# A recurrent attention and mixture-of-experts block on eight cores: contiguous x loaded first, two LayerNorm batches, routing by eight-largest, packed down rows, new engine orders

## The chip, the cores and the metric

The kernel runs on all 8 cores of one Trainium2 chip (two dies of four cores). Every core runs the same program on its own inputs and writes its own 128 of the 1024 output rows; no core waits for another. The metric is the device time of the slowest core in microseconds (us). Engines: PE is TensorE, ACT ScalarE, DVE VectorE, POOL GpSimd, SP the queue that issues the DMAs.

## The reference, cut to what matters

```python
x = L0_attn_x                                  # 1 x 1024 x 256
xn = _layernorm(x, axis=-1)
s = attention(xn)                              # below
g = _silu(_L0_ffn_ref(xn, ...))
x = x + s * g
# attention: 8 heads, two causal softmaxes each, D = 16
q, k, v = xn @ Wq, xn @ Wk, xn @ Wv
o = o1 - lam * o2                              # o1, o2: the two softmaxes times v
o = o * rsqrt(mean(o * o, -1) + EPS) * g * (1 - LAMBDA_INIT);  s = o @ Wo
# experts: 16, hidden 176, top 2 of 4 groups by maximum, then top 4 experts; 2 shared ones
scores = sigmoid(xf @ gate_w.T);  sel = scores + expert_bias
w = chosen scores / their sum
h = silu(xf @ w1[e]) * (xf @ w3[e]);  y = sum_e w[e] * h @ w2[e]
z = silu(xf @ sw1) * (xf @ sw3) @ sw2;  ffn = y + z
```

## The kernel before

Core c owns rows c, c+8, ... (the tile `xo_raw`, 128 rows), and computes queries, experts and output for those; keys and values it computes for all 1024 rows (8 token tiles of 128, `xn`). Everything is float32. Where a product is large, both factors are split into a high part (fp32r) and the rest, and `three` (lines 299 to 303) adds three matmuls: high x high, high x low, low x high.

Phases. (1) LayerNorm: BN_STATS per tile (L676), BN_AGGR (L681), +eps (L683), power -0.5 on POOL (L910), a Newton step on DVE (L687, L688, L694), -mean/std (L697), then the even tiles are normalised on DVE (L701) and the odd ones on ACT (L557). Three batches: own rows, tiles 0 to 3, tiles 4 to 7. (2) `x_transposed` (L375) turns four tiles at a time through PSUM; ACT writes xn_hi (L562), DVE xn_lo (L718). (3) `keys` (a half of 512 tokens: 12 matmuls of 512 columns), evicted as k_hi (ACT, L592) and k_lo (DVE, L739); `values_in` r (12 matmuls of 256 columns, evicted by ACT). POOL spreads the queries by head into qb_hi and qb_lo (`set_apart`, L932; four tensors of 128x512 per call of two chunks). (4) Seven attention steps s: blocks of 8, 7, ... keys tiles. `scores s c` (PE), `maxima` (DVE, L761), `exponentials` (ACT, L607), `combine` (DVE, L824, L827, L831: the two softmaxes into one), `transpose` (PE, L468; ACT evicts), later `weighted_sum` (PE, L500). (5) Beside them nine expert units u: unit 0 is the shared pair, unit u the experts 2u-2 and 2u-1. `split_up` (ACT up_hi L637, POOL up_lo L938), `up u e` (PE, two halves of 352 columns), `tanh` (ACT, L568), `hidden` (DVE, L725, L727), `hidden_t` (PE, L477: three transposes of 128, 128 and 96 columns; ACT evicts in two ops, L629, L630), `down` (PE, L486: three matmuls). up_hi and up_lo have two buffers, so ACT's split of unit u waits for up u-2. (6) Routing on DVE: `route_scores`, `route_groups`, `route_experts`, `route_weights`; a rank compares everything with everything (lines 764 to 774), 4x4 for groups and 16x16 for experts. (7) The end: `variance` (PE), power on POOL (L955), `factors`, `spread`, `output`, gate, sum, store.

What sets the order. Each engine works through its own list in order; `steps()` (line 75) writes the four lists at once, and semaphores order engines against each other. SP issues the transfers in the order of lines 309 to 344: xo, early constants, x 0, x 1, Wq, x 2, up_w of unit 0, x 3, Wk, the gate, small vectors, down_w 0, Wv, late constants, then up_w and down_w of the units; slots are five, so unit 5 waits for unit 0. Before all, PE runs `WARM` = 12 matmuls on zeros.

Of the kernel before, what the change touches and what calls it, by code (L numbers as in the profile page):

```python
# [72 lines left out]
def steps():

    order = {"pe": [], "act": [], "dve": [], "pool": []}

    def add(part, *n, on):
        for engine in on.split():
            order[engine].append((part,) + n)

    def up(u, e):
        add("up", u, e, on="pe")
        add("tanh", u, e, on="act")
        add("hidden", u, e, on="dve")

    def split_up(u):
        if u in LOW:
            for kh in range(KH):
                add("split_up", u, kh, on="act")
                add("split_up", u, kh, on=LOW[u][kh])  # L90

    def turned(u):
        add("hidden_t", u, on="pe act")

    def transposed(s, grp):
        if grp < groups(s):
            add("transpose", s, grp, on="pe act")

    def values(r):
        add("values_in", r, on="pe act")  # L100

    def scores(s, c):
        add("scores", s, c, on="pe")
        add("maxima", s, c, on="dve")

    add("route_scores", on="dve")
    add("keys", 0, on="pe act dve")
    add("x_transposed", 1, on="pe act dve")
    for e in range(2):
        add("tanh", 0, e, on="act")  # L110
    add("hidden", 0, 0, on="dve")
    values(0)
    values(1)
    split_up(1)
    add("route_groups", on="dve")
    add("keys", 1, on="pe act dve")
    add("hidden", 0, 1, on="dve")
    add("route_experts", on="dve")
    values(2)
    split_up(2)  # L120
    scores(0, 0)
    add("route_weights", on="dve")
    add("lambda", on="act dve")
    scores(0, 1)
    turned(0)
    add("exponentials", 0, 0, on="act")
    up(1, 0)
    values(3)
    add("exponentials", 0, 1, on="act")
    up(1, 1)  # L130
    add("down", 0, on="pe")
    add("combine", 0, on="dve")
    for s in range(1, STEPS):
        u = s + 1
        scores(s, 0)
        turned(u - 1)
        scores(s, 1)
        if u < UNITS - 1:
            split_up(u + 1)
        if s <= 2:  # L140
            add("set_apart", 0, s - 1, on="pool")
        add("exponentials", s, 0, on="act")
        up(u, 0)
        transposed(s - 1, 0)
        up(u, 1)
        add("exponentials", s, 1, on="act")
        add("down", u - 1, on="pe")
        transposed(s - 1, 1)
        add("combine", s, on="dve")
        if s == STEPS - 2:  # L150
            add("weighted_sum", 0, 0, on="pe")
            add("weighted_sum", 0, 1, on="pe")
            add("heads_out", 0, on="dve")

    last = UNITS - 1
    turned(last - 1)
    transposed(STEPS - 1, 0)
    add("l_eps", on="dve")
    up(last, 0)
    for g in range(2):  # L160
        add("weighted_sum", 1, g, on="pe")
    add("heads_out", 1, on="dve")
    add("squares", on="dve")
    add("variance", on="dve")
    up(last, 1)
    add("variance", on="pe")
    add("down", last - 1, on="pe")
    add("factors", on="dve")
    turned(last)
    add("spread", on="pe dve")  # L170
    add("output", 0, on="pe")
    add("down", last, on="pe")
    add("output", 1, on="pe")
    return order
# [24 lines left out]
def build(nc, xk, xo, wq, wk, wv, wo, gate_t, vecs, early, late, w13, w2ab, w2c, out):  # L199
    ctx = ExitStack()  # L200
    with ctx:  # L201
# [27 lines left out]
        hid = sb("hid", [P, 2, HID])  # L229
# [792 lines left out]
```

## Time and profile before

| | |
|---|---|
| median of 3 runs | 101.44 us (100.8 to 107.1) |
| the profiled execution | 101.54 us |
| its span, slowest core (core 2) | 99.8 us |
| spans of the eight cores | 97.2 to 99.8 us |
| busy on core 2: PE, PE weight load, DVE, ACT, POOL | 82.4, 68.9, 64.1, 49.6, 44.9 us |
| read from HBM by a core | 12.29 MB |

The span runs from the first to the last instruction of a core; the execution's time is a little longer than that. A busy time counts every instruction of the engine; matmuls are pipelined, so their single durations overlap, and steps between starts tell more. In the rows, "idle before" names what ended the engine's idle time.

### The profile page before, as it was taken

Reading aid. Unit: us, or ns where it says so; the run is one execution under the profiler, and the core shown is the slowest. Engines: PE = TensorE matmul, PEld = TensorE weight load, DVE = VectorE, ACT = ScalarE, POOL = GpSimd, SP = SyncE. Lnnn points to the kernel's source line nnn. Section 1 sums busy time; section 2 is a strip of 40 time slices with the busy share of each in tenths; the row PEclk is TensorE's granted clock in tenths of the full one; section 3 lists DMA queues with packets and bytes.
Section 4 is the critical chain, followed back from the end, with each engine's and each line's share of the span. In section 5 each row is a group of like instructions: output and inputs, shape, how many; then the busy total and the mean of one; then the engine's idle time right before and its main releaser. Section 6 shows DMA issues by size and latency. Waiting matters only on the chain.

```text
span 99.8 us, 1779 instructions; the slowest of 8 cores (97.2 to 99.8 us)
## 1 busy us (share of the span) xinstructions
PE 82.4 (83%) x627; PEld 68.9 (69%) x627; DVE 64.1 (64%) x163; ACT 49.6 (50%) x121; POOL 44.9 (45%) x39
## 2 busy tenths in 40 slices
PE   4912489990899999993999999999999999697550
PEld 1301457760899888982898989979898997495430
DVE  0361665599996199996988888593947346554331
ACT  5002052603553865084895986959686098422010
POOL 3400405599300679500497698935739039006000
PEclk9995555999557999999999999999999999999999
DMA  2778999999998200004701924822000000000001
GB/s 63 157 63 187 395 348 319 260 280 345 322 346 305 106 0 0 0 0 117 316 3 7 341 92 77 356 57 88 0 0 7 7 0 0 0 7 0 0 0 56
DMA packets 5624, 12.53 MB, mean 126 GB/s; under 512 B 912, under 2 KB 2288, under 8 KB 5616
## 3 DMA queue, kind: packets, MB, share of 16 engines
q1 hardware_dynamic: 5616, 12.43, 40.3%
q8 instruction: 5, 0.08, 0.3%
q14 instruction: 3, 0.02, 0.1%
HBM read 12.29 MB, written 0.13 MB: 125 GB/s over the span
## 4 chain that ended last, share of the span: by engine, by line
PE 49%; DVE 18%; DMA 10%; issue 9%; POOL 3%; ACT 3%; SPq 3%; POOLq 2%; ACTq 0%
DMA up_w<-w 10%; PE ps L301 9%; PE ps L302 9%; PE ps L303 9%; PE ps L486 8%; PE ps L375 4%; POOL up_lo L938 3%; PE ps L468 3%; PE ps L357 3%; DVE negmax L761 2%; PE ps L477 2%; DVE rank_a L773 2%; PE ps L500 2%; POOLq L201 2%; DVE xn_lo L718 1%
## 5 line engine op out<-in xcount | busy, mean ns | idle before, releaser
L938 POOL TENSOR_TENSOR up_lo<-up_w,up_hi 128x704 fp32r<-128x704 f32 x16 | 27.3, 1727 | 26.9 <-ACT up_hi L637 26.9
L607 ACT ACTIVATE probs<-ps,negmax 128x1024 f32<-128x1024 f32 (+7 forms) x16 | 11.8, 741 | 3.0 <-DVE negmax L761 3.0
L486 PE MATMUL ps<-down_w,hid_t 128*128 128x256 f32 (+1 forms) x54 | 13.2, 380 | 0.0
L761 DVE TENSOR_REDUCE negmax<-ps 128x1 f32<-128x1024 f32 (+7 forms) x16 | 11.7, 751 | 2.2 <-PE ps L440 2.1
L725 DVE SCALAR_TENSOR_TENSOR th<-th,ps 128x176 f32<-128x176 f32 x18 | 6.0, 336 | 8.9 <-ACT th L568 8.7
L637 ACT ACTIVATE up_hi<-up_w 128x704 fp32r<-128x704 f32 x16 | 11.7, 785 | 0.0
L301 PE MATMUL ps<-up_hi,xo_hi 128*128 128x352 f32 x32 | 11.6, 363 | 0.0
L486 PEld LDWEIGHTS ps<-down_w,hid_t 128*128 128x128 f32 (+1 forms) x54 | 10.0, 190 | 1.0
L302 PE MATMUL ps<-up_lo,xo_hi 128*128 128x352 f32 x32 | 10.3, 323 | 0.0
L303 PE MATMUL ps<-up_hi,xo_lo 128*128 128x352 f32 x32 | 10.3, 322 | 0.0
L629 ACT ACTIVATE hid_t<-ps 128x256 f32<-128x256 f32 x9 | 3.5, 385 | 12.0 <-PE ps L477 12.0
L301 PE MATMUL ps<-k_hi,qb_hi 128*128 128x512 f32 (+3 forms) x24 | 9.4, 391 | 0.0
L302 PE MATMUL ps<-k_lo,qb_hi 128*128 128x512 f32 (+3 forms) x24 | 8.3, 345 | 0.0
L303 PE MATMUL ps<-k_hi,qb_lo 128*128 128x512 f32 (+3 forms) x24 | 8.3, 345 | 0.0
L831 DVE SCALAR_TENSOR_TENSOR probs<-probs,coef 128x1024 f32<-128x1024 f32 (+7 forms) x8 | 7.5, 949 | 0.2
L727 DVE SCALAR_TENSOR_TENSOR hid<-th,route,ps 128x176 f32<-128x176 f32 x16 | 6.4, 398 | 0.6
L676 DVE BATCH_NORM_STATS2 stats<-probs 128x6 f32<-128x256 f32 x8 | 3.0, 418 | 5.8 <-DMA probs<-xk 5.8
L568 ACT ACTIVATE th<-ps 128x176 f32<-128x176 f32 x18 | 5.6, 317 | 2.2 <-PE ps L303 2.1
L910 POOL TENSOR_TENSOR ln_t<-ln_t,power 128x4 f32<-128x4 f32 (+1 forms) x3 | 2.6, 865 | 8.8 <-DVE ln_t L683 8.8
L468 PE MATMUL ps<-c_early,probs 128*128 128x128 f32 x36 | 5.8, 273 | 0.9 <-DVE probs L831 0.9
L301 PEld LDWEIGHTS ps<-up_hi,xo_hi 128*128 128x128 f32 x32 | 6.1, 191 | 0.0
L302 PEld LDWEIGHTS ps<-up_lo,xo_hi 128*128 128x128 f32 x32 | 6.1, 190 | 0.0
(125 smaller groups left out, 185.9 us busy)
## 6 DMA issues: line engine op xcount, KB each, us to landing
up_w<-w SPq DMA_DIRECT2D x9, 704.0 KB, 10.3
down_w<-w2ab SPq DMA_DIRECT2D x9, 256.0 KB, 5.9
probs<-xk SPq DMA_DIRECT2D x4, 256.0 KB, 8.2
down_w<-w2c SPq DMA_DIRECT2D x9, 96.0 KB, 7.2
wraw<-wq SPq DMA_DIRECT2D x1, 256.0 KB, 8.6
wraw<-wk SPq DMA_DIRECT2D x1, 256.0 KB, 9.1
wraw<-wv SPq DMA_DIRECT2D x1, 256.0 KB, 7.7
wraw<-wo SPq DMA_DIRECT2D x1, 256.0 KB, 12.3
```

Source lines behind the costliest of these rows:

```text
L301: nc.tensor.matmul(out_ps, a_hi, b_hi, start=first, stop=False)
L302: nc.tensor.matmul(out_ps, a_hi, b_lo, start=False, stop=False)
L303: return nc.tensor.matmul(out_ps, a_lo, b_hi, start=False, stop=last)
L468: last = nc.tensor.transpose(bank(B_T, P, j % 4 * P), probs[:, s % 2, 0, j * P:(j + 1) * P], ident)
L486: last = nc.tensor.matmul(bank(B_ACC, E), hid_t[0:m, u % 2, n], down_w[0:m, u % SLOTS, n], start=u == 0 and n == 0, stop=u == UNITS - 1 an ...
L607: last = nc.scalar.activation(probs[:, s % 2, c, first * P:first * P + w], ps[:, base:base + w], ACT.Exp, bias=negmax[:, a, c:c + 1], accu ...
L637: nc.scalar.activation(up_hi[:, u % 2, kh], up_w[:, u % SLOTS, kh], ACT.Copy).then_inc(s_uphi, 1)
L725: link(nc.vector.scalar_tensor_tensor(th[:, e], th[:, e], 1.0, bank(B_UP + e, INTER), ALU.add, ALU.mult))
L727: nc.vector.scalar_tensor_tensor(hid[:, u % 2, e * INTER:(e + 1) * INTER], th[:, e], weight, bank(B_UP + e, INTER, INTER), ALU.mult, ALU.m ...
L761: last = nc.vector.tensor_reduce(negmax[:, a, c:c + 1], ps[:, base:base + (a + 1) * P], axis=X, op=ALU.max, negate=True)
L831: last = nc.vector.scalar_tensor_tensor(p1, p2, coef[:, a, 1:2], p1, ALU.mult, ALU.add)
L938: pool.tensor_tensor(out=up_lo[:, u % 2, kh], in0=up_w[:, u % SLOTS, kh], in1=up_hi[:, u % 2, kh].bitcast(F32), op=ALU.subtract).then_inc( ...
```

## The change

Eight parts.

1. x reaches each core as four contiguous blocks of two token tiles (`xk[n]`), before as a slice of a 128 x 8 x 256 array whose rows lie 8 KB apart. SP issues x 0, x 1, early, xo, Wk, x 2, x 3, Wq, gate, vectors, then up_w 0, Wv, down_w 0 and the rest.
2. LayerNorm has two batches: tiles 0 to 3 with the own rows, and tiles 4 to 7. wk_lo moves from POOL to DVE.
3. Both transposes of x use the same two PSUM banks, so the second waits for the evictions of the first; the keys are summed as hi x hi, lo x hi, hi x lo, so that each starts as its part is there.
4. Routing: DVE's eight-largest and match-replace in place of the ranks. `tops` is filled with -BIG once.
5. The hidden rows of four units stand in one ring of 1408 rows, cut into 11 chunks of 128; `down` and `hidden_t` take 2, 3, 3, 3, 2, 3, 3, 3 and, for the last unit, 2 chunks and 96 rows: 25 in all where there were 27. One transfer per unit brings the down weights, one eviction per unit the transposes. `hidden` waits for the ring, not for two buffers.
6. `WARM` is 34.
7. The late constants lose their 16x16 table (130 KB to 2 KB) and come after unit 2.
8. The four lists are written out and differ in every engine: among others, unit 0's up and the logits stand behind keys 0; scores 1 0 to 2 0 are spread between ups, values and transposes; up 5 0, 6 0 and 7 0 come earlier; the variance stands before up 8 1; the last down stands before the output.

The core of the diff:

```diff
-WARM = 12
+RING = 4
+LAST = HID - 2 * P
+WARM = 34
...
+ORDER = {
+    "pe": listed("""
+        x_transposed 0, own, queries, keys 0, x_transposed 1, up 0 0, logits, up 0 1, keys 1, values_in 0, values_in 1, scores 0 0, scores 0 1,
+        values_in 2, hidden_t 0, up 1 0, scores 1 0, up 1 1, values_in 3, scores 1 1, transpose 0 0, scores 2 0, up 2 0, down 0, transpose 0 1,
...
+    "dve": listed("""
...
+        route_scores, keys 1, route_groups, hidden 0 1, maxima 0 0, route_experts, maxima 0 1, route_weights, maxima 1 0, combine 0, hidden 1 0,
...
-            sp.dma_start(xo_raw[:, :], xo).then_inc(d_xo, 16)
-            sp.dma_start(c_early[:, :], early).then_inc(d_early, 16)
             def tokens(n):
-                sp.dma_start(xn[:, 2 * n:2 * n + 2], xk[:, 2 * n:2 * n + 2]).then_inc(d_x[n], 16)
+                sp.dma_start(xn[:, 2 * n:2 * n + 2], xk[n]).then_inc(d_x[n], 16)
 
             tokens(0)
             tokens(1)
+            sp.dma_start(c_early[:, :], early).then_inc(d_early, 16)
+            sp.dma_start(xo_raw[:, :], xo).then_inc(d_xo, 16)
+            sp.dma_start(wraw[:, 1], wk).then_inc(d_wk, 16)
+            tokens(2)
+            tokens(3)
             sp.dma_start(wraw[:, 0], wq).then_inc(d_wq, 16)
...
-                for n, m in enumerate(TILES):
-                    last = nc.tensor.transpose(ps[0:m, B_T * BANK + n * P:B_T * BANK + (n + 1) * P], hid[:, u % 2, n * P:n * P + m], ident)
+                for n, (c, m) in enumerate(chunks(u)):
+                    last = nc.tensor.transpose(ps[0:m, B_T * BANK + n * P:B_T * BANK + (n + 1) * P], hid[:, c * P:c * P + m], ident)
...
+            def wk_parts():
+                dve.wait_ge(s_wkhi, 1)
+                nc.vector.tensor_tensor(wk_lo[:, :, :], wraw[:, 1], wk_hi[:, :, :].bitcast(F32), ALU.subtract).then_inc(s_wklo, 1)
...
+                link(nc.vector.max(g_top[:, 0:8], gm))
+                link(nc.vector.match_replace(found[:, 0:12], g_top.rearrange("p (n o) -> p n o", o=8)[:, :, 0:TOPG], gm, BIG))
+                link(nc.vector.tensor_scalar(pen, found[:, 0:GROUPS], BIG, -BIG, ALU.is_lt, ALU.mult))
+                link(nc.vector.tensor_tensor(masked[:, 8:8 + EXPERTS].rearrange("p (a e) -> p a e", e=PER_GROUP), biased,
+                                             pen.rearrange("p (a o) -> p a o", o=1).to_broadcast([P, GROUPS, PER_GROUP]), ALU.add))
...
-                rank(sel, masked, EXPERTS)
-                link(nc.vector.tensor_scalar(sel, sel, float(TOPK), None, ALU.is_lt))
+
+                link(nc.vector.max(e_top[:, 0:8], masked))
+                link(nc.vector.match_replace(found, e_top.rearrange("p (n o) -> p n o", o=8)[:, :, 0:TOPK], masked, BIG))
+                link(nc.vector.scalar_tensor_tensor(weight_of, found[:, 8:8 + EXPERTS], BIG, sig, ALU.is_ge, ALU.mult))
```

TensorE's list after the warm-up, before (names: c_early is the identity, probs the token tiles, xo_n the own rows, wraw the raw Wq, gw the gate):

```order
L407 MATMUL ps<-c_early,xo_n 128x128 x2
L414 MATMUL ps<-xo_t,wraw 128x128 x4
L357 MATMUL ps<-up_w,xo_t 128x352 x2
L375 MATMUL ps<-c_early,probs 128x128 x8
L357 MATMUL ps<-up_w,xo_t 128x352 x2
L396 MATMUL ps<-gw,xo_t 128x16 x2
L301 MATMUL ps<-xn_hi,wk_hi 128x512
```

The same place of TensorE's list in the changed kernel:

```order
L333 MATMUL ps<-c_early,probs 128x128 x8
L375 MATMUL ps<-c_early,xo_n 128x128 x2
L384 MATMUL ps<-xo_t,wraw 128x128 x4
L348 MATMUL ps<-xn_hi,wk_hi 128x512 x2
L352 MATMUL ps<-xn_hi,wk_lo 128x512 x2
L356 MATMUL ps<-xn_lo,wk_hi 128x512 x2
```

The token transposes moved ahead of the own rows, and both halves of unit 0's up and the logits (L357, L396) moved behind the keys.

VectorE's list between the second half of the keys and the first row maxima (negmax), before:

```order
L739 TENSOR_TENSOR k_lo<-ps,k_hi 128x512 x2
L725 SCALAR_TENSOR_TENSOR th<-th,ps 128x176
L727 SCALAR_TENSOR_TENSOR hid<-th,ps 128x176
L770 TENSOR_TENSOR rank_a<-route 128x256
L771 TENSOR_TENSOR rank_b<-route 128x256
L772 TENSOR_TENSOR rank_b<-rank_b,c_late 128x256
L773 TENSOR_TENSOR rank_a<-rank_a,rank_b 128x256
L774 TENSOR_REDUCE route<-rank_a 128x16
L804 TENSOR_SCALAR route<-route 128x16
L761 TENSOR_REDUCE negmax<-ps 128x1
```

The same place of VectorE's list in the changed kernel:

```order
L687 TENSOR_TENSOR k_lo<-ps,k_hi 128x512 x2
L728 MAX tops<-tops 128x8
L729 MATCH_REPLACE tops<-tops 128x12
L730 TENSOR_SCALAR route<-tops 128x4
L731 TENSOR_TENSOR tops<-route 128x16
L673 SCALAR_TENSOR_TENSOR th<-th,ps 128x176
L675 SCALAR_TENSOR_TENSOR hid<-th,ps 128x176
L709 TENSOR_REDUCE negmax<-ps 128x1
L736 MAX tops<-tops 128x8
L737 MATCH_REPLACE tops<-tops 128x24
```

The choice of groups moved behind the second half of the keys, and the choice of experts moved behind the first maxima.

## Rows read from the trace of the kernel before

**Rows 1.** the page's granted TensorE clock in tenths, 40 slices of 2.5 us

```profile
PEclk9995555999557999999999999999999999999999
```

**Rows 2.** stretches: length; PE, PEld, DVE, ACT, POOL busy; clock, DMA, GB/s

```profile
22.40:25.20 2.80, 0.01 (x1) 0.01 (x1) 2.77 (x4) 1.17 (x4) 2.80 (x4) 0.87 1.03 340
...
24.60:31.20 6.60, 6.01 (x28) 5.98 (x29) 6.24 (x21) 3.66 (x10) 1.13 (x2) 0.50 1.00 331
...
42.50:47.00 4.50, 2.91 (x16) 2.20 (x15) 3.45 (x13) 3.31 (x7) 0.00 (x0) 1.00 0.17 37
...
47.00:84.50 37.50, 37.45 (x355) 33.59 (x355) 26.80 (x58) 28.18 (x74) 24.75 (x16) 1.00 0.27 93
...
84.50:86.20 1.70, 0.82 (x7) 0.57 (x7) 1.59 (x7) 0.55 (x2) 0.17 (x1) 1.00 0.00 0
```

**Rows 3.** timeline of the start: start, duration, engine, line, idle before

```profile
2.90 0.43 DVE L676 BATCH_NORM_STATS2 stats<-xo_raw 128x6 f32<-128x256 f32 x1 [2.90 <-DMA xo_raw<-xo]
...
5.68 0.75 DVE L676 BATCH_NORM_STATS2 stats<-probs 128x6 f32<-128x256 f32 x2 [1.94 <-DMA probs<-xk]
...
9.68 0.75 DVE L676 BATCH_NORM_STATS2 stats<-probs 128x6 f32<-128x256 f32 x2 [2.36 <-DMA probs<-xk]
...
13.17 0.73 DVE L701 TENSOR_SCALAR probs<-probs,mv,ln_t 128x256 f32<-128x256 f32 x2
...
16.14 1.78 PE L375 MATMUL ps<-c_early,probs 128*128 128x128 f32 x8
...
19.42 0.47 PE L301 MATMUL ps<-xn_hi,wk_hi 128*128 128x512 f32 x1
```

**Rows 4.** timeline, a Newton step early and late, POOL beside the late

```profile
12.69 0.16 DVE L688 SCALAR_TENSOR_TENSOR ln_t<-ln_t 128x4 f32<-128x4 f32 x1
...
20.98 0.98 DVE L688 SCALAR_TENSOR_TENSOR ln_t<-ln_t 128x4 f32<-128x4 f32 x1
...
21.91 1.06 POOL L932 TENSOR_TENSOR qb_lo<-q_lo,c_early 128x512 fp32r<-128x512 f32 x1
```

**Rows 5.** stretches of 1 us at the start, columns as in Rows 2

```profile
7.00:8.00 1.00, 0.53 (x2) 0.29 (x2) 0.33 (x1) 0.00 (x0) 0.00 (x0) 0.70 0.84 61
...
9.00:10.00 1.00, 0.00 (x0) 0.00 (x0) 0.32 (x1) 0.00 (x0) 0.00 (x0) 0.50 1.00 320
```

**Rows 6.** timeline, the warm-up matmuls of core 2, then those of core 1

```profile
1.32 4.07 PE L402 MATMUL ps<-zeros 128*128 128x512 bf16 x12 [1.32 <-POOL zeros L912]
...
1.32 5.30 PE L402 MATMUL ps<-zeros 128*128 128x512 bf16 x12 [1.32 <-POOL zeros L912]
```

**Rows 7.** chain and timeline: down, its transposes, half of unit 0

```profile
51.17 1.30 PE ps L486 x6
...
54.03 0.34 PE ps L477 x3
...
17.76 1.35 PE L357 MATMUL ps<-up_w,xo_t 128*128 128x352 f32 x4
```

**Rows 8.** timeline, two 16-wide DVE ops of the routing

```profile
40.11 1.11 DVE L804 TENSOR_SCALAR route<-route 128x16 f32<-128x16 f32 x1
...
42.99 0.23 DVE L811 TENSOR_SCALAR route<-route 128x16 f32<-128x16 f32 x1
```

**Rows 9.** waits; timeline of DVE and POOL around combine 1

```profile
POOL up_lo L938 <- ACT up_hi L637: 26.9, 8, 7.6
...
52.83 0.27 DVE L827 TENSOR_SCALAR coef<-coef,sums,lam_t 128x1 f32<-128x1 f32 x1
...
53.13 2.01 DVE L831 SCALAR_TENSOR_TENSOR probs<-probs,coef 128x896 f32<-128x896 f32 x1
...
52.13 1.05 POOL L932 TENSOR_TENSOR qb_hi<-q_hi,c_early 128x512 fp32r<-128x512 f32 x1
```

**Rows 10.** timeline of the end

```profile
90.22 1.64 POOL L955 TENSOR_TENSOR fac<-fac,power 128x8 f32<-128x8 f32 x1 [5.55 <-DVE fac L849]
...
95.82 0.39 ACT L660 ACTIVATE gate_th<-ps 128x256 f32<-128x256 f32 x1 [3.57 <-PE ps L486]
```

More of the change, by code:

```diff
@@ L65, in placed, with chunks, stat @@
         first += a + 1
+def chunks(u):
+    first = u // RING * RING * HID
+    a, b = ((v * HID - first) // P for v in (u, u + 1))
+    if u == UNITS - 1:
+        return [(a, P), (a + 1, P), (a + 2, LAST)]
+    return [(c, P) for c in range(a, b)]
+W2_AT = [sum(len(chunks(v)) for v in range(u)) * P * E for u in range(UNITS)]
+def stat(i):
+    return i if i < OWN else i + 1
 def groups(s):
     return 2 if BLOCKS[s][0] >= 4 else 1
[L73 to L174, printed above, removed]
@@ L228, in build @@
         th = sb("th", [P, 2, INTER])
[L229 removed]
+        hid = sb("hid", [P, RING * HID])
         hid_t = sb("hid_t", [P, 2, 3, P])
@@ L526, in output @@
                 nc.tensor.matmul(bank(1, E), o_n[:, g], wraw[:, 3, g], start=g == 0, stop=g == 1).then_inc(s_so, 1)
+            parts = {"keys": keys, "x_transposed": x_transposed, "own": own, "queries": queries, "logits": logits, "scores": scores,
+                     "values_in": values_in, "transpose": transpose, "up": up, "hidden_t": hidden_t, "down": down, "weighted_sum": weighted_sum,
+                     "variance": variance, "spread": spread, "output": output}
             for part, *n in ORDER["pe"]:
-                if part == "keys":
-                    keys(*n)
-                elif part == "x_transposed":
-                    x_transposed(*n)
-                elif part == "scores":
-                    scores(*n)
-                elif part == "values_in":
-                    values_in(*n)
-                elif part == "transpose":
-                    transpose(*n)
-                elif part == "up":
-                    up(*n)
-                elif part == "hidden_t":
-                    hidden_t(*n)
-                elif part == "down":
-                    down(*n)
-                elif part == "weighted_sum":
-                    weighted_sum(*n)
-                elif part == "variance":
-                    variance()
-                elif part == "spread":
-                    spread()
-                elif part == "output":
-                    output(*n)
@@ L713, in _ @@
-            variances(5, 4)
+                nc.vector.scalar_tensor_tensor(ln_t[:, 3, first:first + tiles], mv[:, first:first + tiles, 0], -1.0, root,
+                                               ALU.mult, ALU.mult).then_inc(s_rstd, 1)
+                for i in (4 * batch, 4 * batch + 2):
+                    f = stat(i)
+                    nc.vector.tensor_scalar(xn[:, i], xn[:, i], mv[:, f, 0:1], ln_t[:, 1, f:f + 1], ALU.subtract, ALU.mult).then_inc(s_xn_v, 1)
+                if batch == 0:
+                    nc.vector.tensor_scalar(xo_n[:, :], xo_raw[:, :], mv[:, OWN, 0:1], ln_t[:, 1, OWN:OWN + 1], ALU.subtract, ALU.mult).then_inc(s_own, 1)
```

358 lines of the change are left out of this document (166 added, 192 removed).

## The prediction

> **What bounds the kernel now.** Times are those of the profiled execution, whose slowest core, core 2, spans 99.8 us; the execution itself took 101.54 us, so 1.74 us lie around the span, and it sits 0.1 us above the median of the three runs, 101.44 us. Read first the page's line of TensorE's granted clock, slice by slice [rows 1]: from the fourteenth slice to the end it stands at 0.9 or more, and in the first third it falls to 0.5 (1.2 GHz) twice. Then cut that into stretches [rows 2]. From 47.0 to 84.5 us TensorE is busy 37.45 of 37.50 us at clock 1.00: there nothing but less TensorE work helps. The loss stands elsewhere: 2.8 us without any matmul at 22.4, clock 0.50 from 24.6 to 31.2, 1.6 us idle between 42.5 and 47, 0.9 us at 84.5. The timeline of the start [rows 3] says why the first keys matmul runs only at 19.42: the own rows of x let DVE go at 2.90, the first pair of token tiles at 5.68, the second at 9.68, and the transposes of x start only at 16.14. The hole at 22.4 is a small-instruction problem on DVE: a step on 128x4 numbers takes 0.16 us at 12.69 but 0.98 us at 20.98, while POOL builds the query blocks in ops of 1.06 us back to back [rows 4]. So four of them and the normalising of x after them hold the second half of x.
>
> **The change, part by part.** The yardstick is one sum: first keys matmul at 19.4, the heads' variance matmul ends at 89.9 (70.5 us later), then 9.9 us to the end.
>
> *Start.* x comes first, and each of its four pieces is one contiguous block. Today 780 KB (x 0 and 1, early, xo: 512+140+128) are complete near 9 us, since the core moves only 61 GB/s in the eighth microsecond and 320 GB/s in the tenth microsecond [rows 5]. At 320 or more throughout, starting at 2, the same bytes are there by 4.5; I take 5.0. From landing to normalised tokens the old batch needs 9.68 to 13.90, 4.2 us [rows 3, 4]; the new one has a fifth tile and wk_lo (now on DVE, about 0.6) in it: 5.0+4.2+0.8 = 10.0. The 34 warm-up matmuls cover that: 12 take 4.07 us on core 2, of which the last six run at the double rate, and 5.30 on core 1 (0.43 each at 1.2 GHz, 0.21 at 2.4) [rows 6]. 34 then end at 1.3+6x0.43+28x0.21 = 9.8 on the one and, with 12 slow and 22 quick, at 1.3+5.2+4.7 = 11.2 on the other (never raised: 15.9, the upper bound). The slowest core is now one of the latter. Behind: eight transposes 0.9 (half of the 1.78 they take at 1.2 GHz [rows 3]), own 0.2, three ScalarE evictions of about 0.4, 0.4 and 0.6 and two handovers: 2.5 us. Keys start at 13.8, near 12.4 on quick cores, instead of 19.4. A queue point: Wq now sits behind all of x and Wk, and up_w behind it; 2.6 MB at 320 GB/s are there by 10, before TensorE asks at about 17. Cost nothing; were the rate as poor as today, 13.6.
>
> *The body.* Of the 70.5 us I take away the 2.8 idle; 2.8 of the 6.0 us at half clock from 25.2; 1.6 and 0.9 idle [rows 2]. Left 62.4. Shared unit 0's up and the logits move behind the keys: two halves of 1.2 (one took 1.35 partly at half clock) and 0.4 [rows 7], +2.8. Packing the down rows saves two chunks of 27: a unit's six down pieces cost 1.30 and its three transposes 0.34 [rows 7], so 2x(0.43+0.11) = -1.1, one of ScalarE's two evictions per unit too, which hides beside TensorE. The last up half moves behind the variance matmul: six of 0.16, -1.0. Body 63.1.
>
> *New waits.* Routing drops ten rank ops, five of them 256 wide, for two eight-largest and two match ops on 12 and 24 numbers. No row has these; the bounds are a 16-wide op running free, 0.23, and the same held up, 1.11 [rows 8]; I take 0.3, since by size they are nearest to the first. But POOL, which today waits 26.9 us for ScalarE's up_hi [rows 9], is fed early: wv_lo from 18.5, then four query ops, xo_lo, split 1, query ops, split 2, back to back to about 38. DVE ops with two SBUF inputs, or a tensor_scalar on a tile, wait for the POOL op that runs: 0.98 for 0.16 [rows 4], 1.11 for 0.23 [rows 8]. Behind each wait the maxima, behind them the exponentials, and TensorE in order. Walking the new order with these durations: route_groups holds maxima 0 0 by two splits of 1.7, so scores 1 0 starts 2.0 late; route_weights and combine 0 (which like combine 1 in the old trace, 2.01 for about 1.1 [rows 9], may stand behind a POOL op) make transpose 0 0 another 2.4 late. Later ones fit, with margins of about 0.5 us before up 7 and up 8 (ScalarE's split waits for the up two units earlier); 0.5 for these. Sum 4.9. Bounds: 1.5 if POOL and DVE miss each other, 10 if every such op waits a full 1.7.
>
> The Trainium skill (SBUF — State Buffer, section "SBUF: two separate sides") states this as a lock of the shared port pair held for a whole instruction, whoever starts first; by it the 0.98 us rows are no accident, and it speaks against feeding POOL early. By that rule alone every two-input op would wait, which is the upper bound of 10; the trace agrees in most rows, yet a 128x1 tensor_scalar beside a running POOL op took its usual 0.27 [rows 9].
>
> *End.* After the variance matmul: POOL's power done 2.0 later (90.22+1.64), Newton and f_rep to 2.85, spread 3.3, meanwhile up 8 1, down 7 and hidden_t 8 fill 2.6. The last down now stands ahead of the output: 3.3+1.3 = 4.6, gate, two products and store 4.0 (95.8 to 99.8) [rows 10]. 8.6 instead of 9.9.
>
> **Sum:** 13.8+63.1+4.9+8.6 = 90.4; +1.74 = 92.1 us. TensorE stays the bound.
>
> **Rivals.**
> *x is no quicker* (the slow seconds are those of the start, not of the layout). For: core 2's rate rises at 9 us though two more strided pieces follow [rows 5]. Against: xo, whose rows are contiguous, was there at 2.90 [rows 3]. With today's bytes per microsecond xo comes at 8.3, keys at 15, and TensorE idles behind the warm-up, so that transposes, queries and the keys (some 2.5 us of work) run at 1.2 GHz: +1.2+2.5 = 95.8 us.
> [...]
> *The clock falls again* where TensorE waits between transposes and keys, or in the new holes. After 2.8 us without a matmul it stood at 0.50 for 6.6 us [rows 2], price 2.8: 94.9 us.
> *POOL holds DVE* (the other side). If DVE's blocked ops take over as the bound: some 12 on the path (5 in routing, 7 combines) at a full 1.7 are 20 us instead of 4.9, 107 us. From 12.2 us of stalls on it is no gain above 2%, from 16.3 slower by 2%. Against: from step 3 on POOL must again wait for up.
> *It doesn't do what it says*: were the first third hidden behind a later bound, the time would stay 101; but TensorE has no slack after 47.
>
> **How the numbers follow.** My forecast 0.57; x no quicker 0.20; clock 0.14; POOL holds DVE or the gain hidden 0.09, of which 0.03 slower by 2%. 2% is about what a measurement of this kernel can tell from no change. So faster 0.91, same 0.06, slower 0.03. The range goes from stalls of 1.5 with the quick cores' start (13.8 to 12.4: 92.1-3.4-1.4 = 87.3, taken as 87.5) to the first rival with some more stalls, 97.5. I give 92.1.
>
> **What would show it.** Right: keys at 12 to 14 us, clock 1.00 from 4 us on, POOL without holes from 18 to 38, two waits of TensorE of about 2 us before scores 1 0 and transpose 0 0, then no idle until the variance, 8.6 us after it. Wrong: x landing at 9 us; clock 0.5 after 12; eight-largest or match ops near 1 us with POOL idle; holes before up 7 0 or up 8 0.

## The result, and the profile after

The changed kernel takes 90.31 us (median of 4 runs, 90.11 to 91.2) where the kernel before took 101.69 beside it (median of 4, 100.8 to 107.1). The ratio is 0.895, with a 95% interval of 0.883 to 0.906: faster. The forecast was 92.1, with a range of 87.5 to 97.5.

In the profiled execution (90.17 us) the slowest core is core 5, with a span of 88.4 us, 1.8 less than the whole. First the page's slices, which answer to [rows 1]:

```profile
PE   4999989999999999999999998699999979999950
...
POOL 3025004009999991998608968008867087007000
PEclk9999999999999999999999999999999999999999
...
GB/s 4 323 91 273 293 285 363 301 320 328 290 297 351 282 38 0 0 7 0 103 396 94 389 31 4 319 227 124 0 0 0 7 0 0 7 0 0 0 0 59
```

TensorE's granted clock never falls, and POOL is full from the tenth slice, 20 us, to 42 us but for one slice at 34. Next the same core in four stretches: warm-up, to the first keys matmul, to the end of the variance matmul, the end. The columns are those of [rows 2].

```profile
1.30:11.70 10.40, 10.38 (x36) 4.14 (x36) 4.43 (x19) 1.94 (x4) 1.70 (x3) 1.00 0.78 230
11.70:14.30 2.60, 2.13 (x20) 1.77 (x18) 2.38 (x12) 1.85 (x6) 0.24 (x1) 1.00 0.97 303
14.30:79.40 65.10, 63.20 (x568) 55.67 (x567) 51.33 (x115) 43.47 (x102) 40.00 (x27) 1.00 0.42 140
79.40:88.40 9.00, 5.64 (x27) 4.11 (x26) 3.45 (x11) 1.25 (x4) 1.64 (x1) 1.00 0.04 15
```

TensorE works 63.20 of the 65.10 us in the middle. Its list of waits says where the rest is: 1.8 us in two waits for the combine, the longer of them 1.0 us. (The waits for `zeros` and `xo_t` lie before the keys, the one for `f_rep` at the end.)

```profile
PE ps L434 <- DVE probs L764: 1.8, 2, 1.0
PE ps L369 <- POOL zeros L815: 1.3, 1, 1.3
PE ps L384 <- ACT xo_t L518: 0.5, 1, 0.5
PE ps L485 <- DVE f_rep L789: 0.2, 1, 0.2
```

The timeline of the start, on VectorE and then on TensorE, answers to [rows 3]:

```profile
3.96 1.50 DVE L616 BATCH_NORM_STATS2 stats<-probs 128x6 f32<-128x256 f32 x4 [2.98 <-DMA probs<-xk]
6.25 0.43 DVE L621 BATCH_NORM_STATS2 stats<-xo_raw 128x6 f32<-128x256 f32 x1 [0.79 <-DMA xo_raw<-xo]
...
9.71 0.69 DVE L650 TENSOR_TENSOR wk_lo<-wraw,wk_hi 128x512 fp32r<-128x512 f32 x1 [2.35 <-ACT wk_hi L510]
10.32 0.16 DVE L631 TENSOR_TENSOR ln_t<-ln_t 128x5 f32<-128x5 f32 x1
```

```profile
1.31 10.41 PE L369 MATMUL ps<-zeros 128*128 128x512 bf16 x34 [1.31 <-POOL zeros L815]
11.57 1.13 PE L333 MATMUL ps<-c_early,probs 128*128 128x128 f32 x8
...
14.30 0.84 PE L348 MATMUL ps<-xn_hi,wk_hi 128*128 128x512 f32 x2
```

The first four tiles of x are there at 3.96 instead of 5.68 and 9.68. VectorE later stands 2.35 us for Wk, which the warm-up (to 11.7) hides on this core.

One core is a poor measure of the start, since loads land up to some microseconds apart from core to core. So for this table, and for each experiment, three distances were read from the timelines of all eight cores, and the median taken: *start* to the first keys matmul, *body* from there to the first variance matmul, *end* from there to the last instruction. All are medians in us, each of one profiled execution; "ratio" is of the times, against the kernel before on the same chip. Some executions, such as the one of 107.1 us, are longer, with some cores at a lower clock than the others, so the ratios leave them out, and the profile of a_wk_dve is of a mild case of that kind (its core 2 starts at 14.5 and has a clock of 0.981).

| kernel | start | body | end | ratio (95%) |
|---|---|---|---|---|
| before | 18.8 (17.7 to 19.4) | 69.1 | 10.4 | 1 |
| changed | 13.8 (13.4 to 14.3) | 64.5 | 9.6 | 0.895 (0.883 to 0.906) |
| a_strided | 15.9 (14.5 to 18.8) | 64.5 | 9.6 | 0.931 (0.916 to 0.945) |
| a_sp_old | 20.3 | 65.3 | 9.6 | 0.960 (0.955 to 0.964) |
| a_warm12 | 15.3 | 64.9 | 9.6 | 0.909 (0.902 to 0.916) |
| b_warm34 | 17.8 | 69.1 | 10.9 | 0.987 (0.982 to 0.992) |
| a_rank | 14.0 | 72.5 | 9.6 | 0.976 (0.966 to 0.985) |
| b_match | 19.4 | 66.5 | 10.9 | 0.987 (0.977 to 0.997) |
| a_body_old | 14.0 | 64.2 | 10.4 | 0.908 (0.901 to 0.914) |
| b_pack | 18.7 | 68.5 | 10.4 | 1.001 (0.996 to 1.006) |
| a_swap3 | 14.0 | 64.2 | 9.7 | 0.893 (0.888 to 0.899) |
| a_wk_late | 13.5 | 65.6 | 9.7 | 0.902 (0.892 to 0.912) |
| a_wk_dve | 13.2 (12.6 to 14.5) | 64.8 | 9.6 | 0.887 (0.880 to 0.894) |
| a_best | 13.2 | 65.7 | 9.6 | 0.899 (0.891 to 0.906) |

So the change takes 5.0 us from the start, 4.6 from the body and 0.8 from the end. (The slowest cores, 99.8 and 88.4 us, differ by 11.4, a little more than the medians.) Names with a are built on the changed kernel, with b on the kernel before. In the changed kernel the body is the same on all cores within 0.1 us (64.47 to 64.56): what differs between its cores lies before the keys. Parts 2, 3 and 7 of the change (two LayerNorm batches, the shared banks and the order of the key sums, the smaller constants) were not run by themselves; their share of the 5.0 us of start is not known.

### The profile page after: what moved, and what is told of

The parts are those of the page before. It is cut to its first block, busy times and chain, and to the rows that moved or that the text cites. A ratio compares the mean times of both kernels' runs of the same rounds, so it can differ in the third digit from the quotient of the medians.

```text
span 88.4 us, 1776 instructions; the slowest of 8 cores (87.5 to 88.4 us)
## 1 busy us (share of the span) xinstructions
PE 81.4 (92%) x643; PEld 65.7 (74%) x643; DVE 61.7 (70%) x154; ACT 49.1 (56%) x113; POOL 44.4 (50%) x37
## 4 chain that ended last, share of the span: by engine, by line
PE 80%; DVE 9%; issue 4%; ACT 3%; POOL 1%; ACTq 0%; DVEq 0%; POOLq 0%
PE ps L252 12%; PE ps L369 12%; PE ps L253 11%; PE ps L254 11%; PE ps L452 9%; PE ps L434 4%; DVE probs L764 3%; PE ps L310 3%; PE ps L443 2%; PE ps L348 2%; PE ps L333 2%; PE ps L352 2%; PE ps L356 2%; PE ps L466 2%; ACT probs L558 2%
## 5 line engine op out<-in xcount | busy, mean ns | idle before, releaser
L835 POOL TENSOR_TENSOR up_lo<-up_w,up_hi 128x704 fp32r<-128x704 f32 x16 | 29.2, 1833 | 15.2 <-ACT up_hi L591 15.2
L591 ACT ACTIVATE up_hi<-up_w 128x704 fp32r<-128x704 f32 x16 | 12.8, 797 | 1.6 <-PE ps L254 1.6
L452 PE MATMUL ps<-down_w,hid_t 128*128 128x256 f32 (+1 forms) x50 | 12.6, 385 | 0.0
L369 PE MATMUL ps<-zeros 128*128 128x512 bf16 x34 | 10.4, 482 | 1.3 <-POOL zeros L815 1.3
L764 DVE SCALAR_TENSOR_TENSOR probs<-probs,coef 128x1024 f32<-128x1024 f32 (+7 forms) x8 | 10.5, 1322 | 0.2
L253 PE MATMUL ps<-up_lo,xo_hi 128*128 128x352 f32 x32 | 10.3, 323 | 0.0
L254 PE MATMUL ps<-up_hi,xo_lo 128*128 128x352 f32 x32 | 10.3, 322 | 0.0
L452 PEld LDWEIGHTS ps<-down_w,hid_t 128*128 128x128 f32 (+1 forms) x50 | 8.9, 190 | 1.1 <-ACT hid_t L583 0.2
L369 PEld LDWEIGHTS ps<-zeros 128*128 128x128 bf16 x34 | 4.0, 119 | 7.3 <-issue 3.8
L252 PE MATMUL ps<-k_hi,qb_hi 128*128 128x512 f32 (+3 forms) x24 | 8.9, 372 | 0.0
L581 ACT ACTIVATE hid_t<-ps 128x384 f32<-128x384 f32 (+1 forms) x9 | 4.1, 456 | 3.7 <-PE ps L443 3.6
```

The costliest lines, as they stand in the source:

```text
L252: nc.tensor.matmul(out_ps, a_hi, b_hi, start=first, stop=False)
L253: nc.tensor.matmul(out_ps, a_hi, b_lo, start=False, stop=False)
L254: return nc.tensor.matmul(out_ps, a_lo, b_hi, start=False, stop=last)
L369: nc.tensor.matmul(bank(3), zeros[:, 0:P], zeros[:, :], start=True, stop=True)
L452: last = nc.tensor.matmul(bank(B_ACC, E), hid_t[0:m, u % 2, n], down_w[0:m, u % SLOTS, n], start=u == 0 and n == 0, stop=m == LAST)
L591: nc.scalar.activation(up_hi[:, u % 2, kh], up_w[:, u % SLOTS, kh], ACT.Copy).then_inc(s_uphi, 1)
```

## Experiments on the start

**x laid out as before (a_strided).**

```diff
-                sp.dma_start(xn[:, 2 * n:2 * n + 2], xk[n]).then_inc(d_x[n], 16)
+                sp.dma_start(xn[:, 2 * n:2 * n + 2], xk[:, 2 * n:2 * n + 2]).then_inc(d_x[n], 16)
...
-        "xk": lay(x.reshape(NT // 2, 2, P, E).transpose(0, 2, 1, 3)),
+        "xk": lay(x.reshape(NT, P, E).transpose(1, 0, 2)),
```

> The changed kernel with x laid out as before (each partition's rows of all tiles together, so that a piece has a pitch of 8 KB), order of the transfers as changed. Theory A (the slow seconds belong to the start of the program, not to the layout: the changed kernel moves 130, 113 and 117 GB/s in 4 to 7 us with contiguous x too): no difference, 90.3 us within 0.5, x 0 and 1 landing at 3 to 4 us. Theory B (contiguous blocks are what brought x early, as my sum had it): x 0 and 1 land 2 to 4 us later, keys start 2 to 4 us later, 92 to 94 us.

Theory B holds: 2.0 us later in the median, and 18.8 against 14.3 on the slowest core; the ratio rises from 0.895 to 0.931. The body and the end don't change. Its slowest core, core 1, on VectorE, then in stretches of 1 us (columns as before):

```profile
4.29 0.75 DVE L616 BATCH_NORM_STATS2 stats<-probs 128x6 f32<-128x256 f32 x2 [3.31 <-DMA probs<-xk]
9.54 0.75 DVE L616 BATCH_NORM_STATS2 stats<-probs 128x6 f32<-128x256 f32 x2 [4.50 <-DMA probs<-xk]
```

```profile
4.00:5.00 1.00, 1.00 (x5) 0.33 (x4) 0.71 (x2) 0.00 (x0) 0.00 (x0) 1.00 1.11 31
5.00:6.00 1.00, 1.00 (x6) 0.43 (x5) 0.04 (x1) 0.00 (x0) 0.00 (x0) 1.00 0.26 27
6.00:7.00 1.00, 1.00 (x6) 0.49 (x5) 0.00 (x0) 0.00 (x0) 0.00 (x0) 1.00 1.17 80
```

The second pair of tiles lands at 9.5 instead of 4. But the slow microseconds don't go away with contiguous blocks. The changed kernel on its core 5:

```profile
3.00:4.00 1.00, 1.00 (x4) 0.45 (x3) 0.04 (x1) 0.00 (x0) 0.00 (x0) 1.00 1.08 367
4.00:5.00 1.00, 1.00 (x4) 0.30 (x3) 1.00 (x3) 0.00 (x0) 0.00 (x1) 1.00 0.64 130
5.00:6.00 1.00, 1.00 (x4) 0.32 (x3) 0.46 (x2) 0.00 (x0) 0.52 (x2) 1.00 0.52 113
6.00:7.00 1.00, 1.00 (x4) 0.44 (x3) 0.71 (x5) 0.00 (x0) 0.00 (x0) 1.00 0.53 117
```

Over 4 to 8 us the changed kernel moves 152 to 216 GB/s per core, the strided one 56 to 93 on four cores and 209 to 244 on the other four. Contiguous x is through before the slow stretch (2 to 4 us: 257 to 309 GB/s against 123 to 163), and with the pitch of 8 KB half the cores are caught in it far worse. What makes the stretch slow is not shown. The next run, with x contiguous as well but xo and the early constants ahead of it, is slow earlier: 126 to 184 GB/s over 2 to 4 us, and 219 to 272 on all cores over 4 to 8. So it is not tied to 4 to 8 us after the start; in both kernels it lies about where the constants and xo travel, and no run separates these transfers from the moment at which they run.

**The old order of the transfers (a_sp_old).**

```diff
+            sp.dma_start(xo_raw[:, :], xo).then_inc(d_xo, 16)
+            sp.dma_start(c_early[:, :], early).then_inc(d_early, 16)
             tokens(0)
             tokens(1)
-            sp.dma_start(c_early[:, :], early).then_inc(d_early, 16)
-            sp.dma_start(xo_raw[:, :], xo).then_inc(d_xo, 16)
-            sp.dma_start(wraw[:, 1], wk).then_inc(d_wk, 16)
+            sp.dma_start(wraw[:, 0], wq).then_inc(d_wq, 16)
             tokens(2)
...
+            tokens(3)
+            sp.dma_start(wraw[:, 1], wk).then_inc(d_wk, 16)
+            sp.dma_start(gw[:, :, :], gate_t).then_inc(d_gate, 16)
```

> The changed kernel with the old order of the transfers (own rows and constants first, then x 0 and 1, Wq, x 2, up of unit 0, x 3, Wk), x contiguous. Theory A (order is what counts): DVE's one stream now stands at Wk's parts until Wk lands, about 9 to 10 us of bytes later than x (2.6 MB at 320 GB/s), so keys start near 18 instead of 14.5, 93 to 95 us, and some of the start at 1.2 GHz. Theory B (the layout of x is what counts, and Wk has slack): keys at 15 or earlier, 91 us.

Theory A, and more than it gave: the start is 6.5 us later, later even than in the kernel before (18.8), and the ratio is 0.960. VectorE on core 3:

```profile
14.00 0.69 DVE L650 TENSOR_TENSOR wk_lo<-wraw,wk_hi 128x512 fp32r<-128x512 f32 x1 [4.98 <-ACT wk_hi L510]
```

VectorE's new order puts Wk's low part ahead of the Newton steps of all tokens, so x waits 5 us for Wk. The new order of engines needs the new order of loads. What the order of loads is worth under the old order of engines was not run.

**The warm-up, shorter in the changed kernel and longer in the old one (a_warm12, b_warm34).**

```diff
-WARM = 34
+WARM = 12
```

> The changed kernel with 12 warm-up matmuls instead of 34. Theory A (the long warm-up only keeps the clock up; it is also the last to end before the transposes on the slowest core, at 11.7 us): TensorE idle from about 6 to 10.5, transposes start 1 us earlier, but the granted clock is 0.5 over transposes, queries and part of the keys, as over 24.6 to 31.2 in the kernel before: keys start near 14.5 all the same and the time is 2 to 3.5 us longer, 92.5 to 94. Theory B (the warm-up does nothing but hold TensorE's queue): 0.5 to 1 us shorter.

> The kernel before with 34 warm-up matmuls instead of 12. There the warm-up ends near 12 and the transposes of x wait for DVE until 16.1, then comes the hole of 2.8 us at 22.4 after which the clock stood at 0.50 for 6.6 us. Theory A (the long warm-up pays only where the tokens follow it without a hole): at most 1 to 1.5 us shorter (transposes, queries and first keys at 2.4 GHz), the fall of the clock after 24.6 stays; 100 to 101.5 us. Theory B (warm-up is the larger part of the gain at the start): 4 us or more shorter, 97.5 or less.

Both go theory A's way. In the changed kernel 12 matmuls cost 1.5 us of start, where theory A had the keys no later, and 1.4% (0.909 against 0.895, whose intervals just overlap). The stretches on its slowest core show the price:

```profile
4.00:10.00 6.00, 1.44 (x7) 0.40 (x5) 3.31 (x15) 0.63 (x1) 1.70 (x3) 0.79 0.87 214
10.00:16.00 6.00, 4.70 (x20) 4.24 (x21) 4.68 (x18) 2.95 (x7) 1.01 (x1) 0.50 0.99 319
16.00:22.00 6.00, 6.00 (x29) 4.84 (x28) 4.01 (x12) 4.04 (x9) 0.00 (x0) 0.85 0.96 305
```

After 5.4 us without a matmul the clock stands at 0.50 (1.2 GHz) over transposes, queries and the first keys; the eight transposes take 1.94 us instead of 1.13. In the kernel before, 34 matmuls bring 1.0 us of start and 1.3%, and the clock falls later all the same, behind its hole at 22 (0.73 over 22 to 26 us on core 2): of the gain of the whole change the long warm-up is a small part.

**Wk's split behind the first normalising (a_wk_late, a_wk_dve).** The profile of the changed kernel had shown VectorE waiting 2.35 us for Wk with x ready. a_wk_late moves the split on both engines, a_wk_dve only VectorE's part; both have 28 warm-up matmuls. (The lists' lines are cut behind their first entries.)

```diff
 "act":
-        wk_parts, normalise 0, own,
+        normalise 0, wk_parts, own,
 "dve":
-        wk_parts, normalise 0, moments 1,
+        normalise 0, wk_parts, moments 1,
```

> The changed kernel with Wk's split moved behind the first normalising on ScalarE and VectorE, and 28 warm-up matmuls. In the profile VectorE stands idle 2.35 us for Wk with the power already there, and starts its Newton steps at 10.3; the slowest core is held by the warm-up to 11.7. Theory A (Wk's wait and the end of the warm-up are together what holds the start): transposes at about 9.8, Wk's low part ready by 11.5 before the keys ask, keys start at 13.0 to 13.4 instead of 14.5, 89.2 us (1 us shorter). Theory B (Wk lands too late for both orders, or the shorter warm-up lets the clock fall): 90.3 or more, keys at 14.3 or later.

> The changed kernel with Wk's low part behind the first normalising on VectorE only (ScalarE makes the high part first, as in the changed kernel), and 28 warm-up matmuls. With both engines' parts moved, keys started 0.4 us earlier at best and TensorE then waited 0.43 us for the low part of x, because VectorE waited 0.71 us for ScalarE's late high part. Theory A (that was the whole loss): no such wait, keys at 13.0 to 13.9 and 64.8 us of body behind them, 0.5 us shorter than the changed kernel, 89.8. Theory B (the shorter warm-up or VectorE's later second batch costs what is won): 90.3 or more, body over 65.3.

With both moved, ScalarE makes Wk's high part only after its share of the normalising, and everything on VectorE behind it is late. TensorE in the profile of a_wk_late, core 4:

```profile
15.66 1.10 PE L356 MATMUL ps<-xn_lo,wk_hi 128*128 128x512 f32 x2 [0.43 <-DVE xn_lo L666]
```

The start is 0.4 earlier, the body 1.1 longer: besides the 0.43 us of wait these two matmuls take 1.10 instead of the 0.62 of the changed kernel. The keys start as theory A had it, the time is theory B's. With VectorE's part alone moved the start is 0.7 earlier and the body 0.3 longer, as theory A had it. Its ratio, 0.887, is the lowest here, but its interval (0.880 to 0.894) overlaps that of the changed kernel (0.883 to 0.906): a gain of 0.4 us is what the medians of one profile say, and no more is shown. How much of the earlier start comes from the 28 warm-up matmuls is open too, since on five cores of the changed kernel the 34 are the last thing to end before the transposes.

## Experiments on the body

**The old routing by ranks in the changed kernel (a_rank), the new routing in the old one (b_match).** The edit of a_rank, at its core; it also loads the old constants (130 KB) ahead of unit 0's down rows, and VectorE doesn't wait for them. b_match is its reverse in the kernel before.

```diff
...
-                link(nc.vector.max(e_top[:, 0:8], masked))
-                link(nc.vector.match_replace(found, e_top.rearrange("p (n o) -> p n o", o=8)[:, :, 0:TOPK], masked, BIG))
-                link(nc.vector.scalar_tensor_tensor(weight_of, found[:, 8:8 + EXPERTS], BIG, sig, ALU.is_ge, ALU.mult))
+                rank(sel, masked, EXPERTS)
+                link(nc.vector.tensor_scalar(sel, sel, float(TOPK), None, ALU.is_lt))
...
```

> The changed kernel with the old routing by ranks (4x4 and 16x16 comparisons: ten small and wide VectorE ops in place of two eight-largest and two match ops), and the constants for it loaded before unit 0's down rows. Theory A (VectorE's routing stands ahead of maxima 0 0 and 0 1 while POOL runs without a hole, so each op added is a wait for POOL, some of them 1 us and more): VectorE 4 to 7 us busier between 22 and 32, scores 1 0 waits, 2 to 4 us longer, 92.5 to 94. Theory B (there is slack there: TensorE did not wait at all between 28 and 50): less than 1 us.

> The kernel before with the new routing alone (eight-largest and match in place of the ranks), its ops where the rank ops stood. Theory A (the rank ops beside a running POOL hold the maxima, as in the changed kernel with the old routing, where TensorE stood 5.4 us in four waits and then ran at 1.2 GHz): VectorE 5 us less busy, the 1.6 us idle at 42.5 to 47 go, 1.5 to 2.5 us shorter, 99 to 100. Theory B (in the kernel before POOL waits for ScalarE and the ranks have slack; the routing pays only with the early front): within 0.7 us of before.

In a_rank this is the largest effect of all, and at least twice what theory A gave: the body grows by 8.0 us, the ratio goes to 0.976, and most of the gain is lost. VectorE beside POOL in a_rank, on core 2:

```profile
25.00 0.77 DVE L720 TENSOR_TENSOR rank_b<-route 128x16 f32<-128x16 f32 x1
25.81 1.63 DVE L721 TENSOR_TENSOR rank_b<-rank_b,c_late 128x16 f32<-128x16 f32 x1
27.47 1.63 DVE L722 TENSOR_TENSOR rank_a<-rank_a,rank_b 128x16 f32<-128x16 f32 x1
...
40.58 2.60 DVE L780 SCALAR_TENSOR_TENSOR probs<-probs,coef 128x1024 f32<-128x1024 f32 x1
```

```profile
25.70 3.37 POOL L851 TENSOR_TENSOR up_lo<-up_w,up_hi 128x704 fp32r<-128x704 f32 x2
...
40.42 1.69 POOL L851 TENSOR_TENSOR up_lo<-up_w,up_hi 128x704 fp32r<-128x704 f32 x1 [3.29 <-ACT up_hi L593]
```

Ops on 16 numbers last as long as a POOL split. In the kernel before the same op on 16 numbers runs beside an idle POOL:

```profile
30.39 0.17 DVE L772 TENSOR_TENSOR rank_b<-rank_b,c_late 128x16 f32<-128x16 f32 x1
```

All nine ops of the choice of groups take 1.7 us there (30.10 to 31.80) and 6.7 in a_rank (24.80 to 31.54). What follows on TensorE in a_rank, first the waits, then two stretches:

```profile
32.34 0.44 PE L445 MATMUL ps<-c_early,hid 128*128 128x128 f32 x2 [1.50 <-DVE hid L676]
34.72 0.50 PE L254 MATMUL ps<-k_hi,qb_hi 128*128 128x512 f32 x1 [0.96 <-ACT probs L560]
39.71 0.50 PE L254 MATMUL ps<-k_hi,qb_hi 128*128 128x512 f32 x1 [1.00 <-ACT probs L560]
43.24 1.12 PE L436 MATMUL ps<-c_early,probs 128*128 128x128 f32 x4 [1.96 <-DVE probs L780]
```

```profile
30.00:45.00 15.00, 9.57 (x54) 7.98 (x53) 14.45 (x26) 7.19 (x15) 7.39 (x6) 0.91 0.07 31
45.00:50.00 5.00, 5.00 (x21) 4.52 (x20) 2.96 (x6) 1.49 (x3) 1.76 (x2) 0.59 0.01 3
```

5.4 us of waits, with scores 1 0 and transpose 0 0 among them, and then a clock of 0.59 over 5 us, by estimate 2.0 us more (5 x 0.41). In the kernel before, the same exchange (b_match) shortens the body by 2.7 us (its wait of 1.6 at 46.9 goes) but the time by only 1.3%, which is theory A in kind. So the routing is worth 8 us of body in the changed kernel, where POOL runs from 19 to 32 us with one hole of 0.2 us (core 3), and a third of that in the kernel before, where POOL is idle from 26 to 33 (core 2). The nine ops show how POOL brings this about; that it is all of the difference is not isolated, since the two kernels differ in the order of every engine.

In the changed kernel the same stretch of VectorE, on the quick core 3:

```profile
24.27 0.16 DVE L728 MAX8 tops<-tops 128x8 f32<-128x12 f32 x1
24.47 0.09 DVE L729 MATCH_VALUE_LOAD tops<-tops 128x8 f32 x1
24.55 0.15 DVE L729 MATCH_REPLACE8 tops<-tops 128x12 f32<-128x12 f32 x1
24.73 0.47 DVE L730 TENSOR_SCALAR route<-tops 128x4 f32<-128x4 f32 x1
25.24 1.63 DVE L731 TENSOR_TENSOR tops<-route 128x16 f32<-128x16 f32 x1
...
31.14 1.35 DVE L744 TENSOR_SCALAR route<-route 128x16 f32<-128x16 f32 x1
...
34.34 1.28 DVE L764 SCALAR_TENSOR_TENSOR probs<-probs,coef 128x1024 f32<-128x1024 f32 x1
```

```profile
34.47 2.72 POOL L835 TENSOR_TENSOR up_lo<-up_w,up_hi 128x704 fp32r<-128x704 f32 x1 [2.01 <-ACT up_hi L591]
```

Eight-largest and match took 0.16, and 0.09 with 0.15, beside a running POOL. Four ops of this stretch are still held (0.47, 1.63, 1.35 us, and one of 0.41 at 29.16 that takes 0.18 in b_match), where a_rank has seven between 25 and 43 us, the combine among them. The holding goes both ways: the combine at 34.34 started first and ran its 1.28 us, and the POOL split that started beside it took 2.72 instead of 1.7.

**The old order of the body (a_body_old).** From the routing of the experts on, all four engines follow the old loop over the steps (scores, hidden_t, scores, up, transpose, up, down, combine), with the last up half ahead of the variance and output 0 ahead of the last down.

> The changed kernel with its new start, routing, packed rows and end of the first third, but the old order of all engines from the routing of experts on (old steps: hidden_t one place later, transposes at the old places, the last up half ahead of the variance and spread before output 0). Theory A (the new order of the body brings what my sum had: 1.6 us of idle time at 42 to 47, 0.9 at 85, 1.0 and 0.9 at the end): 2.5 to 4.5 us longer, 93 to 95. Theory B (most of the gain is the start and less idle time comes from VectorE being less loaded): within 1.5 us.

Theory B. The body is 0.3 us shorter with the old order, though it holds one more up half (6 x 0.16 = 1.0): for the same work the new order costs 1.3. On its slowest core the old order has one wait of TensorE between the keys and the variance, 0.90 us for the last combine, where the changed kernel has 1.0 and 0.7. The idle 1.6 us of the kernel before don't come back with it; by b_match it was the routing that took them away. The new order earns its cost back at the end, 9.6 with that half against 10.4 without. Two of the eight cores of a_body_old have a longer end, 11.3 and 12.1. The stretches of its slowest core:

```profile
80.00:82.00 2.00, 0.89 (x6) 0.39 (x4) 0.76 (x3) 0.55 (x2) 0.64 (x1) 1.00 0.00 0
82.00:84.00 2.00, 1.44 (x4) 1.16 (x5) 0.48 (x1) 0.00 (x0) 0.00 (x0) 0.67 0.00 0
84.00:86.00 2.00, 2.00 (x6) 1.57 (x5) 0.00 (x0) 0.00 (x0) 0.00 (x0) 0.50 0.00 0
```

After waits of 1.10 and 0.57 us around spread, the last down runs at half the clock. All eight cores of this execution have the same two waits, and the ends of the other six stay at 10.3 to 10.4 us, so the waits are not enough by themselves; what decides it is open. The kernel before shows such an end on one core (11.7), b_match and b_warm34 on four each; in the changed kernel, whose last down fills that gap, no end is above 9.7. The slowest core sets the time, so 0.5 us of body and end in the medians stand beside 1.3% in the ratio (0.908 against 0.895; the intervals overlap).

**The packed down rows alone (b_pack).**

```diff
-TILES = [P, P, HID - 2 * P]
+RING = 4
+LAST = HID - 2 * P
...
-                for n, m in enumerate(TILES):
+                for n, (c, m) in enumerate(chunks(u)):
```

> The kernel before with the down rows packed to 25 chunks alone. My sum: two chunks of 27 less on TensorE, two matmuls and one transpose each, 1.1 us shorter, all of it seen, since TensorE is busy without a hole from 47 to 84. Rival (the last unit, which now has three chunks as before, or the odd units with two and the even with four evictions shift a wait): 0 to 0.5 us.

The body is 0.7 us shorter, not 1.1, and the time is the same: 1.001, with an interval that allows a gain of at most 0.4%. One new wait of 0.27 us before the third piece of scores explains most of the missing 0.4:

```profile
43.63 0.50 PE L314 MATMUL ps<-k_hi,qb_hi 128*128 128x512 f32 x1 [0.27 <-ACT probs L622]
```

Why not even 0.7 us are seen in the time stays open; the start of the slowest core scatters by more than that.

**Covering the two remaining waits (a_swap3, a_best).** a_swap3 is the first exchange alone; a_best has both on top of a_wk_dve. (The lines of the second exchange are cut at their end.)

```diff
-        scores 4 0, transpose 2 1, down 2, hidden_t 3, up 4 0, scores 4 1, transpose 3 0, down 3, transpose 3 1, up 4 1, scores 5 0, up 5 0,
+        scores 4 0, transpose 2 1, down 2, hidden_t 3, up 4 0, scores 4 1, down 3, transpose 3 0, transpose 3 1, up 4 1, scores 5 0, up 5 0,
...
-        transpose 5 0, weighted_sum 0 1, transpose 6 0, up 7 1, hidden_t 6,
+        transpose 5 0, weighted_sum 0 1, up 7 1, transpose 6 0, hidden_t 6,
```

> The changed kernel with down 3 ahead of transpose 3 0 on TensorE, nothing else. In the profile TensorE is idle 1.0 us at 55 before transpose 3 0, which waits for combine 3 (2.42 us beside a running POOL split). Theory A (the stall is a lateness of VectorE that any ready TensorE work covers): down 3's 0.65 us fill it, 0.6 to 1.0 us shorter, 89.5. Theory B (the chain goes through VectorE, so the delay comes back at the next wait): 90.3 within 0.3, idle time moves to up 4 1, up 5 0 or later.

> The kernel of a_wk_dve with two TensorE pieces exchanged on top: down 3 ahead of transpose 3 0 (0.3 us of body won in a run of its own) and up 7 1 ahead of transpose 6 0, which waits 0.73 us for VectorE's combine 6 beside a POOL split. Theory A (waits covered by ready TensorE work add up): 0.5 + 0.3 + 0.4, 89.1 us. Theory B (transpose 6 0 a unit half later makes the weighted sum of the second half wait instead): 89.5 to 90.

The first exchange brings 0.3 us of body, not 1.0, and nothing in the time (0.893 against 0.895), which is theory B: a wait of 0.69 appears before the next transpose (for ScalarE's eviction of the one before, which down 3 no longer hides). The second costs 1.2 us of body, if the first is worth 0.3 here too. TensorE in a_best:

```profile
73.34 0.43 PE L252 MATMUL ps<-up_hi,xo_hi 128*128 128x352 f32 x1 [1.41 <-DVE hid L675]
...
75.63 0.52 PE L443 MATMUL ps<-c_early,hid 128*128 128x128 f32 x3 [0.73 <-ACT at_b L572]
```

The piece meant to cover the wait for VectorE waits for VectorE itself: up 7 1 writes the bank that hidden 6 1 reads, and hidden 6 1 stands behind the held combine 6. Neither theory had that. a_wk_dve with the first exchange alone was not tried.

## Why the prediction was right, and where it missed

The total was 1.8 us too high and inside the range. By its terms, on the slowest core: start 13.8, measured 14.3; body without waits 63.1, measured 63.2; waits 4.9, measured 1.9; end 8.6, measured 9.0. The term that missed is "New waits", 3.0 too long; the start and the end were 0.9 too short together, which brought the total nearer.

- **Start.** The time was near and x came early as foreseen, but not all links held. x was there by 4.0, earlier than the 5.0 taken, but "at 320 or more throughout" is wrong: 113 to 130 GB/s in 4 to 7 us. So xo came at 6.3 and Wk at 9.05, and Wk's split, moved ahead of the Newton steps, delayed them to 10.3. The warm-up (to 11.7, forecast 11.2) covered that on core 5; on three cores TensorE waited 0.7 to 1.2 us for the normalised x, on core 7 hardly because of Wk (0.22 us) but because xo landed at 7.7.
- **The rival "x is no quicker"** was half right as a mechanism: there are slow microseconds with contiguous x as well. It failed as a forecast, because x is in before them. The layout, 8 KB of row pitch against contiguous blocks, is worth 2.0 us in the median and 3.6 points of the ratio. The Trainium skill (DMA: Bandwidth & Descriptors, section "Latency and other measured facts") has copies at 207 GB/s with a row pitch of 512 KiB and at 103 with one of 4 MiB. No run here has such pitches; here 8 KB, at the start of a program on eight cores, was enough on four of the cores (56 to 93 GB/s over 4 to 8 us).
- **Body without waits.** 63.1 against 63.2. The total is close, though one part, the packing, was sized 1.1 and showed 0.7 in the kernel before. The idle 0.9 us at 84.5, taken away here, did not go: it is the wait for the last combine, 0.7 in the changed kernel, and stands there among the waits.
- **New waits.** Placed at scores 1 0 (2.0) and transpose 0 0 (2.4), with 0.5 for the rest. Neither of the two occurred; 1.0 and 0.7 came at transpose 3 0 and 6 0 instead. The holding of VectorE was as foreseen in kind, but I let too many ops pay: two splits were to hold route_groups, one did (25.24, 1.63 us), and combine 0 ran free, 1.28 us, as POOL was idle for 2.0 us then. On core 3 maxima 0 0 was 0.4 us late, the exponentials ended at 29.9, and scores 1 0 began at 31.3: 1.4 us of slack where I had 2.0 of delay. With the rank ops back both predicted waits are there, with two more. So the mechanism holds and the count was off; the measured 1.9 lies near the lower end of my bounds, 1.5 to 10. The eight-largest and match ops (0.09 to 0.17 us) were not held beside a running POOL op.
- **The Trainium skill (SBUF — State Buffer, section "SBUF: two separate sides")** states that the port shared by VectorE and GpSimd is locked for a whole instruction, against a VectorE op with two SBUF inputs among others. The trace agrees for the two-input ops at 25.24 here and at 25.81 and 27.47 in a_rank, each of which ran until a POOL split had ended.
- **"The clock falls again"** did not happen: 1.00 throughout. a_rank shows it was a fair rival: with 5.4 us of waits the clock fell, which cost by estimate 2.0 us more.
- **End.** 9.0 instead of 8.6. Spread came 3.0 us after the end of the variance matmul, not 3.3; but the last down waited 0.24 us for ScalarE's eviction and took 1.56 us, not 1.3, so it ended 5.0 after, not 4.6. Behind it lay the 4.0 us of the sum. What I had not priced is that the fall of the clock at the end of some cores is gone too.

## What to carry to other kernels

Judge a part in the company that it will have: the new routing is worth 1.3 points of the ratio in the old kernel and 8 in the new one, and the old order of loads under the new order of engines starts later than the kernel before (20.3 against 18.8 us). When an edit makes an idle engine busy, count what that engine holds up, in small ops above all, and shorten that list in the same step. Before a ready piece is put into a wait, look whether it waits for the same engine through a bank or a buffer.
